# A second tile for gathered tokens, expert 1's gather moved forward in the queue, and masks written expert by expert

## What was changed

There are two tiles for gathered tokens, used in turn. The second one lies in the memory of `region`, which the search no longer needs when gathers begin. The gather of expert e waits for the transposes of e - 2 in place of e - 1, and the last gather of the sums for those of expert 6 in place of 7. GpSimd issues the gather of expert 1 directly behind that of expert 0, ahead of the gather of expert 0's scores. The semaphores of the gathered parts are doubled. The masks are written with the token index innermost, so that the writes are consecutive and the reads of `key` have a stride of 8 elements; before, it was the reads that were consecutive.

```diff
-        xg = sb("xg", [P, S4, D])
+        xg = [sb("xg", [P, S4, D])[:, :, :], region[:, 0:S4 * D].rearrange("p (s d) -> p s d", s=S4)]
...
-        xg_in = [sem(f"xg_in{i}") for i in range(S4)]
+        xg_in = [[sem(f"xg_in{b}{i}") for i in range(S4)] for b in range(2)]
...
             def gather_x(e):
                 pool.wait_ge(gath_ready, e + 1)
-                if e >= 1:
-                    pool.wait_ge(xt_mm, C4 * e)
+                if e >= 2:
+                    pool.wait_ge(xt_mm, C4 * (e - 1))
                 for s in range(S4):
-                    pool.indirect_dma_start(xg[:, s, :], None, x_d,
-                                            bass.IndirectOffsetOnAxis(gath[:, e, s:s + 1], 0)).then_inc(xg_in[s], 16)
+                    pool.indirect_dma_start(xg[e % 2][:, s, :], None, x_d,
+                                            bass.IndirectOffsetOnAxis(gath[:, e, s:s + 1], 0)).then_inc(xg_in[e % 2][s], 16)
...
             def gather_sums():
-                pool.wait_ge(xt_mm, C4 * E)
+                pool.wait_ge(xt_mm, C4 * LAST)
...
             gather_x(0)
+            gather_x(1)
             gather_scores(0)
-            gather_x(1)
             gather_scores(1)
...
                 for m, op in enumerate((ALU.is_gt, ALU.is_equal)):
-                    ins = nc.vector.tensor_tensor(mask[:, e0:e1, m, :].rearrange("p e t -> p t e"), key[:, :, e0:e1],
-                                                  tb[:, e0:e1].unsqueeze(1).to_broadcast([P, NT, w]), op)
+                    ins = nc.vector.tensor_tensor(mask[:, e0:e1, m, :], key[:, :, e0:e1].rearrange("p t e -> p e t"),
+                                                  tb[:, e0:e1].unsqueeze(2).to_broadcast([P, w, NT]), op)
...
             def transpose_x(e, chunks):
                 for s in range(S4):
-                    pe.wait_ge(xg_in[s], 16 * (e + 1))
+                    pe.wait_ge(xg_in[e % 2][s], 16 * (e // 2 + 1))
```

More of the change, by code:

```diff
@@ L160, in build @@
         warm = sb("warm", [P, 1])
-        before = xg[:, 0:2, :].rearrange("p s d -> p (s d)").rearrange("p (t e f) -> p t e f", e=E, f=E)
-        mass = xg[:, 2:4, :].rearrange("p s d -> p (s d)").rearrange("p (t e f) -> p t e f", e=E, f=E)
+        before = xg[0][:, 0:2, :].rearrange("p s d -> p (s d)").rearrange("p (t e f) -> p t e f", e=E, f=E)
+        mass = xg[0][:, 2:4, :].rearrange("p s d -> p (s d)").rearrange("p (t e f) -> p t e f", e=E, f=E)
         parts = hf[:, :, 0:P]
@@ L284, in gather_sums @@
                 for s in range(S4):
-                    pool.indirect_dma_start(xg[:, s, :], None, out_d,
-                                            bass.IndirectOffsetOnAxis(scat[:, LAST, s:s + 1], 0)).then_inc(xg_in[s], 16)
+                    pool.indirect_dma_start(xg[E % 2][:, s, :], None, out_d,
+                                            bass.IndirectOffsetOnAxis(scat[:, LAST, s:s + 1], 0)).then_inc(xg_in[E % 2][s], 16)
             pool.wait_ge(probs_out, 16)
             gather_x(0)
+            gather_x(1)
             gather_scores(0)
-            gather_x(1)
             gather_scores(1)
@@ L725, in y_sum @@
                 dve.wait_ge(added[s], 16 * LAST)
-                dve.wait_ge(xg_in[s], 16 * (E + 1))
-                nc.vector.scalar_tensor_tensor(ysb[:, s, :], ybank[n % 2][:, :], score[:, LAST % 2, s:s + 1], xg[:, s, :],
+                dve.wait_ge(xg_in[E % 2][s], 16 * (E // 2 + 1))
+                nc.vector.scalar_tensor_tensor(ysb[:, s, :], ybank[n % 2][:, :], score[:, LAST % 2, s:s + 1], xg[E % 2][:, s, :],
                                                ALU.mult, ALU.add).then_inc(y_ev, 1)
@@ L757, in transpose_x @@
                     for s in range(S4):
-                        last = nc.tensor.transpose(xbank[j % 2][:, s * P:(s + 1) * P], xg[:, s, j * P:(j + 1) * P], ident)
+                        last = nc.tensor.transpose(xbank[j % 2][:, s * P:(s + 1) * P], xg[e % 2][:, s, j * P:(j + 1) * P], ident)
                     last.then_inc(xt_mm, 1)
             def transpose_x0(s):
-                pe.wait_ge(xg_in[s], 16)
+                pe.wait_ge(xg_in[0][s], 16)
                 for j in range(C4):
-                    last = nc.tensor.transpose(x0bank(s)[:, j, :], xg[:, s, j * P:(j + 1) * P], ident)
+                    last = nc.tensor.transpose(x0bank(s)[:, j, :], xg[0][:, s, j * P:(j + 1) * P], ident)
                 last.then_inc(xt_mm, 1)
```

## The computation

```python
probs = softmax(xr @ gate_w.T)                # xr: rotated x, (4096, 512)
scores_sel = _xmoe_route(probs)               # (4096, 8), top 512 tokens of each expert, else 0
h = gelu(einsum('nd,efd->enf', xr, w1))       # w1: (8, 512, 512)
y_e = einsum('enf,edf->end', h, w2)           # w2: (8, 512, 512)
y = einsum('ne,end->nd', scores_sel, y_e)
out = x + y
```

## Where the time went without the edit

| what | value |
|---|---|
| time, median of 3 runs | 286.99 us (284.66 to 287.0) |
| time of the profiled execution | 287.53 us |
| its span in the profile | 285.7 us |
| mean granted TensorE clock | 0.918 of full speed |
| TensorE (PE) busy | 243.5 us, 85% |
| VectorE (DVE) busy | 209.0 us, 73% |
| ScalarE (ACT) busy | 151.6 us, 53% |
| GpSimd (POOL) busy | 142.8 us, 50% |
| share of PE in the chain that ended last | 70% |

### One profiled run, no edit

How to read it: one execution, slowest core, us unless ns; L and a number is a source line. 1 busy time by engine, 2 the same in 40 slices (tenths; PEclk the granted TensorE clock), 3 DMA queues, 4 the chain that set the end, 5 groups by cost and what they waited for, 6 DMA issues and landing times.

```text
span 285.7 us, 3951 instructions
## 1 busy us (share of the span) xinstructions
PE 243.5 (85%) x1371; PEld 186.7 (65%) x1371; DVE 209.0 (73%) x506; ACT 151.6 (53%) x281; POOL 142.8 (50%) x104
## 2 busy tenths in 40 slices
PE   0867767756697599999999999999999999999980
PEld 0635432212496488888888888888888888888760
DVE  4399978998289767689789789978978966961230
ACT  5430206685354545686577567658647746754200
POOL 0000000001757238858885885885888588572521
PEclk9996869575799689999999999999999999999995
DMA  6999999910518215953892692496389259065520
GB/s 229 426 422 420 479 321 385 313 47 2 147 37 327 80 31 155 311 93 110 308 173 73 233 250 47 143 321 114 107 291 192 74 188 174 8 78 69 149 110 37
DMA packets 12483, 53.40 MB, mean 187 GB/s; under 512 B 2720, under 2 KB 2976, under 8 KB 9248
## 3 DMA queue, kind: packets, MB, share of 16 engines
q1 hardware_dynamic: 4208, 35.31, 33.8%
q0 software_dynamic: 8256, 17.85, 28.0%
HBM read 44.63 MB, written 17.96 MB: 219 GB/s over the span
## 4 chain that ended last, share of the span: by engine, by line
PE 70%; DVE 13%; DMA 6%; issue 3%; ACT 3%; POOL 2%; POOLq 0%; SPq 0%; ACTq 0%; DVEq 0%
PE bank L775 20%; PE bank L777 19%; PE bank L776 19%; PE bank L758 5%; DMA xg<-in_x,gath 4%; PE bank L856 2%; ACT region L411 2%; DVE xg L597 2%; POOL xg L260 2%; DMA region<-in_xt 2%; DVE region L645 2%; PE bank L835 1%; DVE csum L603 1%; DVE rank L601 1%; DVE xg L602 1%
## 5 line engine op out<-in xcount | busy, mean ns | idle before, releaser
L260 POOL DMA_INDIRECT xg<-in_x,gath x32 | 50.6, 1582 | 101.4 <-DVE gath L529 69.3
L478 DVE SCALAR_TENSOR_TENSOR w1rot<-w1raw,rot,w1rot 128x512 f32<-128x512 f32 x84 | 63.0, 750 | 4.6 <-ACT w1rot L314 2.7
L276 POOL DMA_INDIRECT out<-ysb,scat x32 | 53.8, 1680 | 19.8 <-DVE ysb L727 8.0
L775 PE MATMUL bank<-xh,w1h 128*128 128x512 f32 (+1 forms) x144 | 53.5, 371 | 0.0
L776 PE MATMUL bank<-xl,w1h 128*128 128x512 f32 (+1 forms) x144 | 52.8, 367 | 0.0
L777 PE MATMUL bank<-xh,w1l 128*128 128x512 f32 (+1 forms) x144 | 52.7, 366 | 0.0
L775 PE MATMUL bank<-w2h,hh 128*128 128x512 f32 x128 | 52.5, 410 | 0.0
L777 PE MATMUL bank<-w2h,hl 128*128 128x512 f32 x128 | 50.7, 396 | 0.0
L776 PE MATMUL bank<-w2l,hh 128*128 128x512 f32 x128 | 50.7, 396 | 0.0
L507 DVE TENSOR_TENSOR hl<-hf,hh 128x512 fp32r<-128x512 f32 x32 | 22.0, 688 | 27.8 <-ACT hh L345 27.8
L268 POOL DMA_INDIRECT score<-probs_scratch,pidx x32 | 34.3, 1072 | 9.8 <-issue 9.8
(11 more groups left out here) (128 smaller groups left out, 328.1 us busy)
## 6 DMA issues: line engine op xcount, KB each, us to landing
region<-in_xt SPq DMA_DIRECT2D x8, 1024.0 KB, 9.3
w1raw<-in_w SPq DMA_DIRECT2D x8, 1024.0 KB, 9.9
w2raw<-in_w SPq DMA_DIRECT2D x8, 1024.0 KB, 4.9
xg<-in_x,gath POOLq DMA_INDIRECT x32, 3.8
score<-probs_scratch,pidx POOLq DMA_INDIRECT x32
out<-ysb,scat POOLq DMA_INDIRECT x32, 8.6
ch<-in_ch SPq DMA_DIRECT2D x1, 368.5 KB, 8.0
cf<-in_cf SPq DMA_DIRECT2D x1, 149.0 KB, 2.9
```

Of the source, the lines that this page charges most:

```text
L260: pool.indirect_dma_start(xg[:, s, :], None, x_d, bass.IndirectOffsetOnAxis(gath[:, e, s:s + 1], 0)).then_inc(xg_in[s], 16)
L276: pool.indirect_dma_start(out_d, bass.IndirectOffsetOnAxis(scat[:, e, s:s + 1], 0), ysb[:, s, :], None, compute_op=ALU.add if e < LAST els ...
L478: ins = nc.vector.scalar_tensor_tensor(dst, w1raw[:, e % 2, i, :], rot[:, j, i:i + 1], dst, ALU.mult, ALU.add)
L775: nc.tensor.matmul(dst, ah, bh, start=first, stop=False)
```

## Forecast, written ahead of the run

Gain was possible only before 112 us, where TensorE waited for expert 1's gather, with VectorE the next limit. Savings of 4.5 us (clock up) and 1.9 us (down) were weighed to 3.6 us: 283.4 us, range 281.6 to 286.2.

## On the chip

The kernel now needs 1.3% less time.

| | kernel before | changed kernel |
|---|---|---|
| time, median of 8 runs each | 286.34 us (284.66 to 288.07) | 282.65 us (281.08 to 283.36) |
| ratio, with its 95% interval | | 0.9869 [0.9835, 0.9903] |
| time of the profiled execution | 287.53 us | 282.13 us |
| its span | 285.7 us | 280.3 us |
| mean granted TensorE clock | 0.918 | 0.932 |

The change makes the kernel 1.3% faster, 3.7 us by the medians (2.8 to 4.7 us by the interval).

The account below looks back on a forecast made before the run.

Parts of the forecast that it names:

- 6 us at a granted clock of 0.57: TensorE from 97 to 103 us, after its 5.39 us wait: the low clock costs 6 x 0.43 = 2.6 us more.
- VectorE was the next limit: VectorE, busy until 96.88 us, takes expert 1's x_low only then; TensorE waits some 3 us, to about 97.6 us.
- An estimate of 0.4 us: Two small masks on the chain, 0.72 us: consecutive writes should save about 0.4 us; the six others are hidden.
- Nothing for later experts: From 112 us on TensorE has no gap and full clock, so later experts' earlier gathers and scatters gain nothing.
- the first case: The shorter TensorE wait leaves the clock up: 4.1 us before layer 1 of expert 1, 4.5 us with the masks.
- 107.4 us forecast: Start of layer 1 of expert 1, after three quarters of layer 2 at full clock; it was 111.5 us.
- 9.8 had been put: From TensorE's wait ending at about 97.6 us, three quarters of layer 2 run until layer 1 at about 107.4 us.
- the case with the clock down: TensorE's clock falls again after the shorter wait: 1.5 us before layer 1 of expert 1, 1.9 us with the masks.
- The forecast's way to a loss: Gathers share DMA engines, expert 0's parts land late, layer 1 starts some 2 us later: about 290 us; slower 0.05.

## Looking back

### Why the prediction was right

**The main cause.** TensorE stood idle for 5.39 us in the trace of before, because the rows of expert 1 arrived late: their gather waited for the only tile to be transposed and was issued from 82.18 us. With two tiles and that one gather freed, and the masks, the order of issue and all later waits as before, the kernel took 0.985 of its time (0.9815 to 0.9885); the full change took 0.9869 (0.9835 to 0.9903). In both traces the stage between the end of layer 1 of expert 0 (its last slot matmuls, which make a token list) and layer 1 of expert 1 takes 16.3 us where it took 21.25.

Waiting for the tile is not all that made these rows late. Held until 82.18 us, the gather met a long subtraction on VectorE, which stretched the issue of its second part by 2.1 us, and the loads of the next weights, beside which its last part took 7.8 us to land (the rows are in the last section). With the 0.95 us for an issue and the 3.4 to 3.8 us for a landing of the changed kernel, the four parts would have been in by about 90 us, before TensorE wanted them at 90.81; that is an estimate from these rows, and no run here tests it.

**The clock came back with it.** The prediction took 6 us at a granted clock of 0.57 behind the wait as 2.6 us of extra cost. With the old wait filled by 22 matmuls, the data as late as ever, the stage was 2.9 us shorter in the trace (18.36 against 21.25 us) and the kernel 0.9936 of its time (1.1 to 2.6 us less). So by the traces, of the 4.9 us by which the change shortens the stage, 2.9 us are matmuls that no longer run at 1.2 GHz, and 2.0 us are less waiting. By the timed runs the clock's part is smaller, 1.8 us (1.1 to 2.6) of the 4.3 us that freeing the one gather gave beside it. The Trainium skill ("TensorE: Matmul & The Clock Gate", HAM oscillation — how this bites in real kernels) says that a TensorE whose wait for a DMA between stretches of work is long enough is throttled and starts the next stretch cold. The trace agrees, with 0.57 behind the 5.39 us wait; behind the changed kernel's wait of 3.07 us, which VectorE ended, the clock was 1.00.

**VectorE was the next limit, as forecast.** The prediction expected a wait of some 3 us, to about 97.6 us, for the first x_low of expert 1. It is 3.07 us long and ends at 96.98 us. With two x_low moved ahead of a w1 rotation and an h split in VectorE's order, TensorE's wait was 1.29 us, the stage 1.3 us shorter, and the kernel took 0.9791 of the time of before (0.9747 to 0.9835, four runs).

**The masks: right, and too small to time.** An estimate of 0.4 us was made for the two masks on the chain. They went from 0.72 to 0.44 us, and the first gather was issued 0.33 us earlier (69.44 us against 69.77). Alone they gave a ratio of 0.9998 (0.9966 to 1.003). The six others became 0.94 us shorter (1.92 to 0.98 us), and VectorE waits for ScalarE behind them for 2.12 us where it waited 0.86.

**Nothing for later experts, as forecast.** TensorE is busy 24.00 of 24 us from 112 to 136 us before and after, and from the start of layer 1 of expert 1 to the end the kernel before takes 174.0 us and the changed one 174.1 us. Putting the late waits back for experts 2 to 7 took nothing away.

**Where the sum was loose.** The prediction weighed two cases, 4.5 us less with the clock up and 1.9 us with it down, to 3.6 us; 3.7 us were measured. In the trace only the first case occurs, and there the step that was a little off is the start of layer 1 of expert 1: 107.4 us forecast, or 107.0 with the masks, and 106.19 found. VectorE's dense stretch began 0.6 us earlier, the masks' part included, and from the end of TensorE's wait to layer 1 it took 9.2 us where 9.8 had been put. So by the traces the gain is 5.4 us, and by the timed runs 3.7 (2.8 to 4.7). That the weighted number lies so close is partly luck: the case with the clock down, weighed in with about a third, is not what the trace shows. Where the difference between trace and timed runs comes from stays open. The same shortfall of about 1 us shows with the filled wait (2.9 us traced, 1.8 us timed), which would fit a wait that in most runs costs less clock than in the profiled one; of the untraced executions only the mean clock is known (0.916 to 0.935 in the 16 of the kernel before), not that of the stretch behind the wait.

**What slower would have needed.** The forecast's way to a loss was that the two gathers would delay each other. The transposes of expert 0's parts began 0.4 to 1.0 us earlier than before (73.05, 74.30, 75.70 and 80.21 us against 73.41, 74.91, 76.67 and 80.80), so nothing was delayed.

### What to carry to other kernels

A second buffer is worth what the one stage gains in which its wait ends last: here one gather of eight mattered, and memory that a finished stage had left was enough for it. Before adding the buffer, look also at what the late transfer meets on its way; here the issue of one part took 2.1 us longer beside a busy VectorE, and the last part landed some 4 us later beside other loads. Price a wait on TensorE together with the clock behind it, and read off the engine that comes next in line before adding up, since it keeps part of the wait (3.07 of 5.39 us here) until its own order of work is changed too. Compare a stage in two traces, not their spans: one trace here had a span 3.5 us shorter from a stage that the edit did not touch.

### What was not expected of the hardware

- The clock in the search stage differs between executions with the same code there: 0.70 from 38 to 63 us in the changed kernel, 0.81 in the one with the masks alone, whose masks came 2.7 us earlier than in the trace of before (62.42 against 65.08 us), where the stretch also had 0.70.
- A strided write costs VectorE a lot. Two masks of 64 elements per partition, written at a stride of 128 bytes, took 0.72 us together, and two of 192 took 1.92 us: 1.20 us for 256 further elements, 4.7 ns each. Written consecutively, from reads at a stride of 32 bytes, they took 0.44 and 0.98 us, 2.1 ns for each further element. The pair of 192, before and after:

```profile
79.00 1.92 DVE L540 TENSOR_TENSOR mask<-key,tb 128x192 f16<-128x192 f32 x2
```

```profile
78.09 0.98 DVE L540 TENSOR_TENSOR mask<-key,tb 128x192 f16<-128x192 f32 x2
```

  The Trainium skill ("SBUF — State Buffer", Door 1: The DMA port swizzle) says that accesses that cross to another 16-byte line pay a penalty. Both forms cross a line with every element, one in its writes and one in its reads. The trace agrees in that both cost more than a subtraction of consecutive fp32 elements (L486, 512 elements in 0.68 us, 1.3 ns each), and shows that the time per element is more than twice as high with the writes strided.
- The issue of a gather on GpSimd stands still while VectorE runs a long subtraction. In the trace of before, the second part of expert 1's gather took 3.06 us to issue, where the others took 0.95 to 1.27 us; VectorE was splitting w2 (w2_low) meanwhile:

```profile
83.38 2.28 DVE L491 TENSOR_TENSOR w2l<-w2raw,w2h 128x2048 fp32r<-128x2048 f32 x1
83.43 3.06 POOL L260 DMA_INDIRECT xg<-in_x,gath  x1 [0.30 <-issue]
```

  The issue ended 0.83 us after the subtraction. In the six traces 54 issues of gathers began during such a subtraction of 2048 elements (w1_low or w2_low) and ended 0.81 to 0.83 us after it, wherever in it they had begun; one that began in its first 0.03 us took 0.94 us as usual.
- The last part of expert 1's gather landed 7.8 us after its issue in the trace of before, when it was issued at 88.06 us, behind the loads of the next w2 and w1 (85.69 and 86.08 us, let go by the end of that same subtraction). The first part, issued at 82.18 us, took 3.4 us. Issued before all this, from 74.64 to 78.40 us, the four parts of the changed kernel landed after 3.4 to 3.8 us. Their landing times, least, median and most, before and after:

```profile
DMA to landing us min/median/max: 3.4/8.0/8.6
```

```profile
DMA to landing us min/median/max: 3.4/3.6/3.8
```
